# Causal mask on the diagonal score blocks: a VectorE addition in PSUM in place of the identity products

### What does this kernel compute?

```python
scores = jnp.einsum('bhqd,bhkd->bhqk', q, kg) * scale
causal = jnp.tril(jnp.ones((S, S), dtype=bool))
scores = jnp.where(causal[None, None], scores, jnp.finfo(scores.dtype).min)
attn = jax.nn.softmax(scores, axis=-1)
out = jnp.einsum('bhqk,bhkd->bhqd', attn, vg)
```

### Which lines change?

The second matrix product of each head and unit is taken out, and with it the two bf16 tiles and the two ScalarE copies that filled them. VectorE now adds the mask, in fp32, to the diagonal block of both heads in one instruction (128 x 256 elements, PSUM to PSUM) when the scores are there, and takes the maximum after that.

```diff
-    m.ident_b = sb("ident_b", [P, P], BF16)
...
-        m.causal_b = sb("causal_b", [P, P], BF16, scope)
...
-    s.mask_ready = sem("mask_ready")
+    s.masked = sem("masked")
...
             mm = pe.matmul(m.ps[:, B_S + 2 * (n % 2) + r, 0:(i + 1) * P], m.qf[half, t, i * P:(i + 1) * P],
-                           m.kf[half, t // 4, 0:(i + 1) * P], start=True, stop=False)
-        if n == 0:
-            pe.wait_ge(s.mask_ready, b + 1)
-        for r in range(2):
-            mm = pe.matmul(m.ps[:, B_S + 2 * (n % 2) + r, i * P:(i + 1) * P], m.ident_b[:, :], m.causal_b[:, :],
-                           start=False, stop=True)
+                           m.kf[half, t // 4, 0:(i + 1) * P], start=True, stop=True)
         mm.then_inc(s.s_mm, 1)
...
-    act.activation(m.causal_b[:, :], m.causal[:, :], ACT.Copy).then_inc(s.mask_ready, 1)
...
         dve.wait_ge(s.s_mm, first + (n + 1))
+        diagonal = banks[:, :, i * P:(i + 1) * P]
+        dve.tensor_tensor(diagonal, diagonal, m.causal[:, :].unsqueeze(1).to_broadcast([P, 2, P]), ALU.add
+                          ).then_inc(s.masked, 1)
+        dve.wait_ge(s.masked, first + (n + 1))
         dve.tensor_reduce(m.row_max[:, n % 4, :], banks[:, :, 0:(i + 1) * P], AX.X, ALU.max, negate=True).then_inc(s.row_max, 1)
...
-            act.activation(m.ident_b[:, :], m.ident, ACT.Copy)
```

More of the change, by code:

```diff
@@ L19 @@
 F32R = mybir.dt.float32r
-BF16 = mybir.dt.bfloat16
 I32 = mybir.dt.int32
```

### Where does the old version spend its time?

One profiled execution on the slowest core, in us unless ns is written; L12 is line 12 of the kernel. 1 busy time (PEld: TensorE's weight loads), 2 busy tenths in 40 slices (PEclk: granted clock), 3 DMA queues, 4 the chain that ended last, 5 costly groups with the idle time before them and its releaser, 6 DMA issues.

```text
span 2658.6 us, 43656 instructions
## 1 busy us (share of the span) xinstructions
PE 2536.0 (95%) x15678; PEld 2059.1 (77%) x15678; DVE 2077.0 (78%) x3214; ACT 1479.9 (56%) x3046; POOL 1526.0 (57%) x1098
## 2 busy tenths in 40 slices
PE   6899999999999889999989999999999999999998
PEld 4788888888887668967867888888888876798686
DVE  4899999999996267564788999999999953675547
ACT  5656555565555445475465655556555555545743
POOL 5576666666664546853355666666666620477532
PEclk9999999999999989999999999999999999999999
DMA  5444444444434744522624444344444433355053
GB/s 172 143 147 149 155 155 144 141 154 155 154 137 138 243 163 124 169 64 67 187 95 135 155 155 150 139 155 151 155 155 140 145 115 119 90 145 149 2 154 119
DMA packets 175605, 370.93 MB, mean 140 GB/s; under 512 B 21024, under 2 KB 22560, under 8 KB 174880
## 3 DMA queue, kind: packets, MB, share of 16 engines
q1 hardware_dynamic: 168768, 357.64, 40.7%
q10 hardware_dynamic: 6624, 10.51, 1.1%
HBM read 356.67 MB, written 11.40 MB: 138 GB/s over the span
## 4 chain that ended last, share of the span: by engine, by line
PE 76%; DVE 14%; ACT 4%; issue 3%; DMA 2%; POOL 0%; SPq 0%; ACTq 0%; DVEq 0%
PE ps L358 13%; PE ps L360 13%; PE ps L359 13%; PE ps L1115 4%; PE ps L1137 4%; PE ps L1139 4%; PE ps L1138 4%; PE ps L1527 3%; PE ps L1528 3%; PE ps L1103 3%; PE ps L1120 3%; PE ps L1091 2%; DVE ps L1315 2%; DVE s_tok L1369 2%; PE ps L1904 1%
## 5 line engine op out<-in xcount | busy, mean ns | idle before, releaser
L542 POOL TENSOR_TENSOR w_lo<-raw,w_hi 128x512 fp32r<-128x512 f32 x612 | 902.3, 1485 | 399.5 <-ACT w_hi L535 390.6
L535 ACT ACTIVATE w_hi<-raw 128x512 fp32r<-128x512 f32 (+1 forms) x724 | 452.9, 628 | 434.9 <-PE ps L1139 188.2
L358 PE MATMUL ps<-xl,w_hi 128*128 128x512 f32 x1472 | 595.9, 405 | 15.6 <-DVE xl L619 7.2
L360 PE MATMUL ps<-xh,w_hi 128*128 128x512 f32 x1472 | 577.1, 392 | 0.0
L359 PE MATMUL ps<-xh,w_lo 128*128 128x512 f32 x1472 | 575.6, 391 | 0.0
L1315 DVE TENSOR_TENSOR_SCAN ps<-eL,ident 128x512 f32<-128x512 f32 x256 | 458.7, 1792 | 0.5
L1224 ACT ACTIVATE Xd<-Xk,to_end 128x64 f32<-128x64 f32 x768 | 222.0, 338 | 355.9 <-DVE Xk L1307 355.9
L1427 POOL TENSOR_TENSOR yacc<-yacc,ysq 128x512 f32<-128x512 f32 x112 | 145.1, 1296 | 432.5 <-ACT ysq L1243 432.5
L358 PEld LDWEIGHTS ps<-xl,w_hi 128*128 128x128 f32 x1472 | 277.8, 189 | 79.3 <-issue 11.2
L360 PEld LDWEIGHTS ps<-xh,w_hi 128*128 128x128 f32 x1472 | 277.2, 188 | 61.5
L359 PEld LDWEIGHTS ps<-xh,w_lo 128*128 128x128 f32 x1472 | 278.2, 189 | 55.8 <-issue 2.6
(11 more groups left out here) (255 smaller groups left out, 5069.0 us busy)
## 6 DMA issues: line engine op xcount, KB each, us to landing
raw<-in_wf SPq DMA_DIRECT2D x548, 256.0 KB, 4.2
eL<-step_decay SPq DMA_DIRECT2D x128, 512.0 KB, 4.0
eC<-chunk_decay SPq DMA_DIRECT2D x128, 384.0 KB, 4.5
raw<-in_wi SPq DMA_DIRECT2D x168, 256.0 KB, 2.7
raw<-mixed SPq DMA_DIRECT2D x64, 256.0 KB, 2.6
q_scale<-in_q_scales SPq DMA_DIRECT2D x56, 256.0 KB, 3.6
taps_late<-in_wf SPq DMA_DIRECT2D x18, 256.0 KB, 3.4
taps_first<-in_wf SPq DMA_DIRECT2D x18, 256.0 KB, 3.9
```

The costliest lines, as they stand in the source:

```text
L358: pe.matmul(out, hi, xlo, start=first, stop=False)
L360: return pe.matmul(out, hi, xhi, start=False, stop=last)
L535: act.activation(m.w_hi[:, n % RING, :], src, ACT.Copy).then_inc(s.hi_ready, 1)
L542: pool.tensor_tensor(m.w_lo[:, n % RING, :], src, m.w_hi[:, n % RING, :].bitcast(F32), ALU.subtract).then_inc(s.lo_ready, 1)
```

### How fast was the old version?

| what | value |
|---|---|
| time, median of 3 runs | 2659.09 us |
| the profiled execution: its time, its span | 2660.38 us, 2658.6 us |
| TensorE busy | 2536.0 us (95%) |
| VectorE busy | 2077.0 us (78%) |
| ScalarE busy | 1479.9 us (56%) |
| GpSimd busy | 1526.0 us (57%) |
| chain that ended last | PE 76%, DVE 14%, ACT 4% |
| 1138 to 1216 us, units of the first entry (78.00 us) | PE busy 71.70, DVE 46.61, ACT 64.50, POOL 43.44 us |
| 2443 to 2521 us, units of the second entry (78.00 us) | PE busy 71.75, DVE 46.43, ACT 64.33, POOL 43.42 us |

### Faster or slower?

The edit hardly moved the run time (+0.48%).

The kernel after the change takes 2672.22 us, the median of 4 runs (2669.85 to 2676.18), beside 2659.25 us for the kernel before. The ratio is 1.0048, with a 95% interval of 1.0036 to 1.0060: 13 us slower, and by the interval 10 to 16 us.

What follows compares the result with a forecast made beforehand. It took a chain over TensorE, VectorE and the exponentials to bound each 9.22 us group: 0.9 us added, 0.45 off, 0.1 for a second loop. 16 groups times 0.55 us, about 9 us, gave 2668 us, range 2662 to 2674.

Steps and rivals of the forecast that it cites:

- The place: Forecast: outside the attention units nothing of weight changes, so the sum is made over their groups of four, 9.22 us each.
- the additions of the first and the fourth unit: Mask additions on VectorE, forecast to fall where VectorE has time and so to add nothing to a group.
- The price of one addition: VectorE's addition before the second and third units' maxima: 415 ns, estimated 0.45 us with its wait, 0.9 for two.
- two pairs of products: TensorE's mask products of the first and second unit, forecast to leave the chain: 0.23 us each, together 0.45.
- a second loop: VectorE's reciprocals, GpSimd's scaling of the second unit, TensorE's transposes: both additions in, one unit's product out; 0.1 us added.
- The way to the other side: TensorE's order alone sets the period: all four pairs off, 14 us, 2645 us; chance of faster by over 0.2% 0.06.
- the first loop: Chain from TensorE over VectorE's maxima and the exponentials back to TensorE: 9.22 us a group, forecast 0.45 us longer.

### Why was the prediction right, and what it mis-sized?

The main cause of the slowdown is that the two additions for the second and the third unit of each group stand in both loops over several engines that can set the group's length, and of the four pairs of identity products that left only two lie in the one loop and one in the other. With the mask added by VectorE for these two units alone, the kernel took 1.0059 (1.0044 to 1.0074) of the time before; with the additions of the other two units alone it took 1.0006 (0.9996 to 1.0015), no loss. The group went from 9.23 to 9.96 us, and 16 groups of it make 11.7 of the 13 us measured (2659.25 to 2672.22 us).

The prediction said 2668 us within 2662 to 2674. Point by point:

- The place was right: the two stretches in which the units run, 12.3 us longer in all, carry the loss, and nothing outside did.
- That the additions of the first and the fourth unit are beside the path was right: 2660.9 us with them alone, beside 2660.78 us for the kernel before in the same turns.
- The price of one addition was right. It was put at 0.45 us with the wait for its own end. The addition took 425 ns, and in the chain it adds 0.46 us in front of the second unit's maximum (0.44 and a gap of 0.02) and 0.46 in front of the third's (0.35, 0.02, and a maximum that counts 0.70 instead of 0.61 us because it no longer overlaps the operation before it). The two together are 0.92 us.
- The forecast took 0.45 us for two pairs of products off that, in the loop from TensorE over VectorE and the exponentials back to TensorE. That sum was right for this loop: with GpSimd's part of the work cut, so that the other loop is out of the way, the group lasted 9.71 us, and 9.22 + 0.92 - 0.45 is 9.69.
- For a second loop it added 0.1 us. In this one VectorE's reciprocal after the third unit's maximum releases GpSimd, which scales the second unit's probabilities, and TensorE transposes them ahead of the next second unit's scores; it loses only one pair of products. This term was mis-sized. The second loop was no shorter than the first: with the additions put only where they cost nothing, it closed in 9.23 us, the length of a group before the change. So it set the group at once, and took 0.92 us less the one pair of products, 0.85 + 0.23 us of scores and products against 0.87 us of scores alone: 0.92 - 0.21 = 0.71 us, where 0.73 was measured and 0.55 forecast. The gap of 0.18 us in 16 groups is 2.9 us of the 4 us by which the time was forecast too low; the remaining 1 us is less than the runs differ among themselves (2669.85 to 2676.18 us).
- The way to the other side, that TensorE's order alone sets the group, would have been a gain of 14 us. Without products and without additions the kernel took 0.9990 (0.9980 to 1.0000) of the time before, some 3 us of gain: TensorE was 98% busy in that stretch, and yet the four pairs of products in a group, of some 0.23 us each, were worth 0.21 us together.

That the loop through GpSimd, and not VectorE's stretch alone, sets the group after the change was shown by leaving out one of the two GpSimd scalings in it (the second head of the second unit): the group fell from 9.96 to 9.71 us and the kernel to 1.0038 (1.0024 to 1.0052) of the time before, against 1.0048 with it. The intervals of the two ratios overlap, so it is the length of the group, the same in every group of the steady part, that shows it. It fell by 0.25 us and not by the 1.24 us that were left out, since the first loop, from TensorE over VectorE and ScalarE's exponentials, lies right behind at 9.71 us.

The wait that a profile names moves more easily than the time. With the additions of the first and the fourth unit alone, the weight loads of the transposes waited 18.3 us for GpSimd in all, against 3.8 us before and 20.2 us after the full change, at the time of the kernel before; TensorE had only come earlier. With the additions of the second and the third unit alone they waited 5.7 us, and the kernel was as slow as with all four.

### What carries over to other kernels?

In a pipeline of units with several engines, price a change by the loop that brings a unit's work back to the same point in the next group: add up every loop that passes through the changed operation, not only the one that the chain of waits names, because a chain shows one of several that are equally long. A step of the chain can also be no wait at all: the timeline tells whether the operation had begun before the one that is named as its cause ended. Work moved from a busy engine to an idle one costs what it adds to the longest loop; here 0.46 us twice, against 0.21 us that the change took off that loop, while the busy share said that TensorE was full and VectorE was not. A wait that grows is no cause unless the time grows with it.

### What did the runs show of the hardware?

TensorE's clock stayed at its upper level of 2.4 GHz (granted 1.00) from 1154 to 1210 us although its busy time there fell from 55.04 to 49.36 of 56 us. At the start of the units it did fall, in both kernels: TensorE stood idle for 3.88 us before the third unit's scores in the kernel before and for 4.57 us in the one after, and in the stretch 1142 to 1146 us the granted clock was 0.50, the lower level of 1.2 GHz, in both; in 1146 to 1150 us it was 0.93 and 0.68. The same two pairs of scores, the third and the fourth unit's, took 2.12 us there in the kernel after, against 0.70 and 0.49 us in a later group. It happens once in a batch entry and in both kernels. The entries became longer by 5.91 and 6.35 us, and eight groups of 0.73 us are 5.84 us of either, so by this estimate all else at the start and the end of the units, the longer stay at the lower level included, adds no more than about 0.5 us to an entry.

VectorE's wait for its own addition, which the next instruction needs, shows as a gap of 0.02 us in the chain each time. It also ends an overlap: the third unit's maximum counts 0.70 us behind the addition, against 0.61 us before the change, where it followed another operation without a wait and overlapped the end of it. Together that is an estimate of some 0.1 us for a wait; no run leaves the wait alone out. The Trainium skill, VectorE: DVE Perf Modes, section "The DRAIN you can't avoid", found for eight copies that a semaphore after each costs nothing extra; the trace of this case doesn't agree with that for the third unit's maximum, by the 0.09 us of the lost overlap.
